# Holding back the first eight result gathers of a mixture-of-experts layer, one TensorE tile each

## The diff under test

Ahead of each of the first eight gathers GpSimd waits until TensorE has done the gate and up products of one more tile: gather n (from 0) waits for tile 71 + n, so the eighth waits for the last tile of the loop. No other work is changed.

```diff
+        BESIDE = 8
...
             pool.wait_ge(sem("H_step"), 7)
             stored((NJ1 + 1) // 2)
-            for t, k in early:
+            for n, (t, k) in enumerate(early):
+                if n < BESIDE:
+                    pool.wait_ge(sem("H_gu_ps"), NJT - BESIDE + n + 1)
                 back(t, k)
             stored((NJT + 1) // 2)
```

## The program it belongs to

```python
x = hidden_states.reshape(-1, h)
logits = jnp.einsum('th,eh->te', x, gate_w)
probs = jax.nn.softmax(logits, axis=-1)
topk_w, topk_idx = jax.lax.top_k(probs, TOP_K)
topk_w = topk_w / jnp.sum(topk_w, axis=-1, keepdims=True)
...
g = jnp.einsum('th,ehi->tei', x, w1)
u = jnp.einsum('th,ehi->tei', x, w3)
act = jax.nn.silu(g) * u
expert_out = jnp.einsum('tei,eih->teh', act, w2)
out = jnp.einsum('teh,te->th', expert_out, scores)
```

## Baseline

| | before |
|---|---|
| time, median of 3 runs (lowest to highest) | 1202.96 us (1201.38 to 1203.91) |
| profiled execution: its time / span of its trace | 1199.95 us / 1198.1 us |
| TensorE busy, share of the span | 1013.9 us, 85% |
| VectorE busy | 771.4 us, 64% |
| ScalarE busy | 521.6 us, 44% |
| GpSimd busy | 455.4 us, 38% |
| 64 gathers, busy time, and of one | 62.2 us, 972 ns |
| busy in 1100 to 1120 us: TensorE, VectorE, GpSimd | 20.00, 9.85, 13.47 us |
| busy in 1140 to 1160 us: TensorE, VectorE, GpSimd | 0.00, 7.66, 15.30 us |

### One profiled run, no edit

One profiled execution on the slowest core, in us unless ns is written; L12 is line 12 of the kernel. 1 busy time (PEld: TensorE's weight loads), 2 busy tenths in 40 slices (PEclk: granted clock), 3 DMA queues, 4 the chain that ended last, 5 costly groups with the idle time before them and its releaser, 6 DMA issues.

```text
span 1198.1 us, 20142 instructions
## 1 busy us (share of the span) xinstructions
PE 1013.9 (85%) x7349; PEld 768.1 (64%) x7349; DVE 771.4 (64%) x2093; ACT 521.6 (44%) x1278; POOL 455.4 (38%) x436
## 2 busy tenths in 40 slices
PE   4888799987898999999899999999899838999500
PEld 3666588876446754775576788888666627888400
DVE  6999833338857877972746676364899774655533
ACT  3576433234336733862625221333576563334100
POOL 0389834400064401462000010000499606555776
PEclk9899899998699999999998999999999958999855
DMA  9500154410010000001000290000123024555643
GB/s 300 217 1 2 38 163 137 126 43 1 1 51 21 2 1 19 2 15 41 1 1 1 65 275 1 1 1 1 43 90 124 2 71 139 161 163 158 187 128 113
DMA packets 59448, 87.03 MB, mean 73 GB/s; under 512 B 21315, under 2 KB 50749, under 8 KB 56541
## 3 DMA queue, kind: packets, MB, share of 16 engines
q1 hardware_dynamic: 51917, 65.48, 17.1%
q0 software_dynamic: 7440, 20.33, 6.2%
HBM read 59.03 MB, written 26.76 MB: 72 GB/s over the span
## 4 chain that ended last, share of the span: by engine, by line
PE 50%; DVE 17%; issue 16%; POOL 11%; ACT 4%; DMA 1%; SPq 0%; POOLq 0%; DVEq 0%
PE ps L1524 5%; PE ps L2852 5%; POOL pack_F L3108 5%; PE ps L923 5%; PE ps L2256 5%; PE ps L936 5%; PE ps L2866 2%; PE ps L2267 2%; DVE work L725 2%; PE ps L2334 1%; POOL work L622 1%; PE ps L2286 1%; PE ps L408 1%; PE ps L2844 1%; PE ps L2300 1%
## 5 line engine op out<-in xcount | busy, mean ns | idle before, releaser
L2199 POOL TENSOR_TENSOR work<-work 128x512 f32<-128x512 f32 x64 | 65.4, 1042 | 114.8 <-DVE work L2001 114.8
L3100 POOL DMA_INDIRECT dpack<-hall_rows,tile_idx x79 | 75.0, 950 | 86.1 <-DVE tile_idx L3009 38.4
L622 POOL TENSOR_TENSOR work<-work 128x624 f32<-128x624 f32 (+1 forms) x64 | 78.4, 1226 | 36.9 <-DVE work L726 35.8
L2852 PE MATMUL ps<-big,work 128*128 x316 | 83.6, 388 | 0.0
L2143 ACT ACTIVATE work<-ps,work 128x256 f32<-128x256 f32 x128 | 59.0, 476 | 26.0 <-DVE work L1996 26.0
L3108 POOL DMA_INDIRECT pack_F<-expert_rows,back_idx x64 | 62.2, 972 | 19.5 <-issue 19.5
L3013 DVE TENSOR_TENSOR work<-work,ps 128x128 f32<-128x128 f32 x79 | 22.9, 290 | 67.1 <-ACT work L2914 67.1
L1524 PE MATMUL ps<-work,pack_F 128*128 128x256 f32 x288 | 63.4, 379 | 0.7 <-ACT work L1586 0.7
L530 ACT COPY work<-ps 128x640 f32<-128x640 f32 x64 | 44.3, 692 | 44.2 <-PE ps L408 43.7
L304 POOL TENSOR_TENSOR hall<-hall,mask_add 128x1232 f32<-128x1232 f32 x16 | 41.6, 2619 | 56.4 <-DMA hall<-in_fside 56.4
L1524 PEld LDWEIGHTS ps<-work,pack_F 128*128 128x128 f32 x288 | 54.4, 190 | 8.1 <-ACT work L1586 0.9
(11 more groups left out here) (537 smaller groups left out, 2723.1 us busy)
## 6 DMA issues: line engine op xcount, KB each, us to landing
expert_rows<-work SPq DMA_DIRECT2D x39, 256.0 KB
masked_bias<-hall SPq DMA_DIRECT2D x8, 1232.0 KB, 5.2
dpack<-masked_bias SPq DMA_DIRECT2D x8, 1232.0 KB, 5.4
hall<-in_fside SPq DMA_DIRECT2D x8, 616.0 KB, 7.4
dpack<-in_pack_D SPq DMA_DIRECT2D x1, 4115.0 KB, 16.6
big<-in_w SPq DMA_DIRECT2D x4, 1024.0 KB, 11.6
big<-in_pack_B SPq DMA_DIRECT2D x1, 2052.0 KB, 10.5
pack_F<-in_pack_F SPq DMA_DIRECT2D x1, 2052.0 KB, 23.4
```

Source lines behind the costliest of these rows:

```text
L622: gp.tensor_tensor(p, p, A["rs"][:, k % 2, :].rearrange("p (h o) -> p h o", o=1).to_broadcast([P, HPC, SK[L]]), ALU.mult).then_inc(s("pn_r ...
L2199: nc.gpsimd.tensor_tensor(LW["p"][:, u, heads, :], LW["p"][:, u, heads, :], LW["rs"][:, u, heads].rearrange("p (h o) -> p h o", o=1).to_br ...
L2852: mm = nc.tensor.matmul(ps[:, GU_B[j % 2], 0:2 * INTER], MW["xT"][:, j % 2, c * P:(c + 1) * P], big[:, bass.ds(at + c * 2 * INTER, 2 * INT ...
L3100: gp.indirect_dma_start(out=fetched(j), out_offset=None, in_=hall_rows[:, :], in_offset=bass.IndirectOffsetOnAxis(ap=tile_idx[:, j:j + 1], ...
```

## Expected

The prediction took GpSimd's almost unbroken queue of gathers to bound the end, with no work added or removed. Gather 7 starting 4.0 us later gave 1202.96 + 4.0 = 1207.0 us, range 1204.7 to 1209.0.

## Timing with the edit

The edit hardly moved the run time (+0.28%).

| | before | after |
|---|---|---|
| time, median of 35 runs each (lowest to highest) | 1202.79 us (1197.26 to 1207.1) | 1205.53 us (1201.22 to 1214.02) |
| ratio, 95% interval | | 1.0028 (1.0017 to 1.0039) |
| profiled execution, span | 1198.1 us | 1202.3 us |
| TensorE busy | 1013.9 us | 1014.9 us |
| GpSimd busy | 455.4 us | 454.5 us |

The ratio says +3.4 us (0.0028 x 1202.8; the interval is +2.0 to +4.7 us); the two medians lie 2.7 us apart, inside that interval. Busy time hardly moved: the same work starts later.

A forecast was written before the change was run, and what follows sets the result against it.

The forecast's parts named there:

- GpSimd's queue of gathers bounds the end: End of kernel: gathers run almost back to back to 1190.76 us; for the last 65 us only they set the time.
- the release of the eighth gather sets the loss: Gather 7, released by tile 78 at 1122.82 us, starts near 1123.1 against 1119.07: 4.0 us later, 56 gathers shifting with it.
- the held gathers would follow TensorE's pace: Between gathers 0 and 7: a TensorE tile sets the step, about 1.6 us instead of 1.25.
- TensorE gains nothing: Loop beside the gathers: TensorE runs a tile each 1.63 us and isn't held up by them; faster kernel 0.02.
- up to 1.7 us of the queue behind the eighth gather might be gaps: Gather 7 to 63: 71.69 us against 70.0 of steps; gaps could leave +2.3 us, 1205.3 us; within 0.2% 0.12.

## Looking back

### Why the prediction was right

The kernel became 3.4 us slower (ratio 1.0028, interval 1.0017 to 1.0039) because the eighth gather of the experts' results now starts 4.0 us later, and behind it stand 56 more gathers that GpSimd issues without a pause and for which everything at the end waits. The forecast was 4.0 us slower, 1207.0 us; the measured median is 1205.53 us. Whether the loss is above 0.2% (2.4 us), to which the forecast gave 0.86, the runs leave open: their interval begins at +2.0 us. Point by point:

- That GpSimd's queue of gathers bounds the end: right. With the first gather alone held until the last tile, the queue started 13.3 us later (15.80 instead of 2.50 us behind the last group's first fetch) and the span ended 13.0 us later. The queue handed the delay on almost whole.
- That the release of the eighth gather sets the loss, and the seven waits before it add nothing of their own: right. With only the eighth gather held, that gather started 15.29 us behind the last group's first fetch, against 15.30 with all eight held, and the kernel took 3.6 us more than before, against 3.4. The forecast had placed it from three rows of the trace: the end of the last tile's gate and up products, 0.28 us from a TensorE end to a GpSimd start, and the old start. That gave +4.0 us; the trace has +4.03.
- That the held gathers would follow TensorE's pace of about 1.63 us a tile: right from the third on (starts at 1115.85, 1117.48 and 1119.11 us). The first started at 1113.10 us, 0.78 us after its release at 1112.32 and not 0.28, and the second followed it at the queue's own step of 1.25 us. The forecast had left out these 0.5 us, and it was luck that they did no harm: they were made up before the eighth gather. With the first gather alone held until the last tile they did show, in a start 13.3 us later where the same way of reckoning gives 12.8.
- That TensorE gains nothing: right. From the last group's first fetch to TensorE's last products are 16.00 us in the kernel before, in the changed one, and in the one with no gather beside the loop.
- That up to 1.7 us of the queue behind the eighth gather might be gaps that swallow part of the shift: these weren't gaps. GpSimd's idle time before a gather is 0.30 or 0.31 us throughout this stretch; the surplus is gathers that themselves take longer than the usual 0.95 us: nine of the 64 before (1.05 to 1.15 us), seven after (1.06 to 1.21 us). The stretch from the eighth gather to the last shrank by 0.47 us, 0.35 of it in the busy time of the gathers, and so 4.0 became 3.5 in the trace.

The slow gathers can be looked up. In the kernel before, three stand in a row, beside twelve adds that VectorE does without a break once the loop has ended, as the timelines of GpSimd and VectorE show:

```profile
1125.34 0.94 POOL L3108 DMA_INDIRECT pack_F<-expert_rows,back_idx  x1 [0.30 <-issue]
1126.59 1.15 POOL L3108 DMA_INDIRECT pack_F<-expert_rows,back_idx  x1 [0.31 <-issue]
1128.04 1.13 POOL L3108 DMA_INDIRECT pack_F<-expert_rows,back_idx  x1 [0.30 <-issue]
1129.47 1.13 POOL L3108 DMA_INDIRECT pack_F<-expert_rows,back_idx  x1 [0.30 <-issue]
...
1125.40 5.97 DVE L3053 SCALAR_TENSOR_TENSOR x<-pack_F,work,x 128x256 f32<-128x256 f32 x12
```

In the changed kernel the results of the third token tile haven't yet landed, VectorE has only eight adds to do, and one gather of this stretch is slow:

```profile
1126.27 1.10 POOL L3109 DMA_INDIRECT pack_F<-expert_rows,back_idx  x1 [0.30 <-issue]
1127.67 0.95 POOL L3109 DMA_INDIRECT pack_F<-expert_rows,back_idx  x1 [0.31 <-issue]
1128.92 0.94 POOL L3109 DMA_INDIRECT pack_F<-expert_rows,back_idx  x1 [0.30 <-issue]
...
1126.08 4.01 DVE L3054 SCALAR_TENSOR_TENSOR x<-pack_F,work,x 128x256 f32<-128x256 f32 x8
```

The Trainium skill, in "GPSIMD Engine Reference", section "8. Key points", says that GpSimd shares its interfaces to the on-chip memory with VectorE and contends with VectorE instructions that have two inputs there, as these adds have. The traces agree in part: of the gathers that overlap such adds 9 of 30 before and 7 of 31 after took over 1 us, and of the others none; most that overlap them take about 0.95 us (the first shown of the kernel before and the last two of the changed one). No run separated this cause, so it is argued and not shown, and it concerns half a microsecond.

The other possibilities were measured too. Sixteen waits for tiles already done made no difference (ratio 0.9996, 0.9978 to 1.0015; the trace +0.14 us), so the wait instructions aren't the cause. In the traces, with the last tile releasing the eighth gather the loss was 3.5 us, with it releasing the fourth 9.0 and the first 13.0: fewer waits, more time, and roughly the 1.25 us of each gather that could have been issued in the meantime (5.45 us for four and 3.99 for three, where 1.25 each makes 5.0 and 3.75).

### What to carry to other kernels

On an engine whose queue runs without a pause to the end, as GpSimd's did here, an added wait costs the difference between the moment it lets go and the moment at which the engine would have got there, and of several waits only the largest difference counts; a wait already met when the engine gets there cost nothing. Read both moments from the timeline of the kernel before, and ask first what spare time stands behind them: here there was next to none, since a gather took GpSimd 1.25 us with its step to the next, though the data lay ready. Gathers that run beside a matmul loop and take nothing from it are the cheapest ones of the whole queue; held back, they are paid for behind the loop, at 1.25 us each in this kernel.

### What the runs showed that was not expected

- The first gather pays more for its release than the others. With eight gathers held, with four and with one, gather 0 started 0.8 us after the end of the products that released it (0.78, 0.77 and 0.78 us), while a later gather started 0.27 to 0.28 us after its own release. The length of the wait is not the reason: the eighth gather, held alone for 4.32 us, started 0.27 us after its release. Gather 0 stands behind other waits, for the stores and for its index table; that these have a part in it wasn't tried.
- A gather keeps GpSimd 0.95 us but its rows land 2.8 us (median, 2.7 to 4.3 in the changed kernel) after the issue, and the final adds started 2.71 us after the last gather did (1194.99 to 1197.70 us). The Trainium skill, "Perfetto Trace Analysis", section "DMA Instruction — SWDGE (GPSIMD)", says that the profiler ends such an instruction when the descriptors have been written and not when the data have moved; the trace agrees, with 0.95 beside 2.8 us.
- The traces differ by up to 7.5 us ahead of the change (the last group's first fetch starts at 1107.80 us before, at 1115.32 with four gathers held). One place of this lies near 680 to 710 us. Each row below gives a stretch and its length, the busy time of TensorE, its weight loads, VectorE, ScalarE and GpSimd (with the number of instructions), TensorE's granted clock as a share of 2.4 GHz, the DMA share and GB/s. The kernel before:

```profile
680.00:690.00 10.00, 8.63 (x67) 7.17 (x66) 7.74 (x27) 3.62 (x7) 0.00 (x0) 1.00 0.80 226
690.00:700.00 10.00, 7.80 (x71) 6.88 (x72) 8.33 (x18) 6.13 (x11) 1.61 (x7) 1.00 1.18 287
700.00:710.00 10.00, 10.00 (x81) 8.32 (x74) 6.52 (x16) 1.22 (x3) 1.66 (x4) 1.00 1.10 359
```

and the kernel in which only the eighth gather waits:

```profile
680.00:690.00 10.00, 8.63 (x46) 7.17 (x45) 6.44 (x23) 2.76 (x6) 0.00 (x0) 0.77 0.80 224
690.00:700.00 10.00, 9.23 (x69) 8.58 (x69) 7.04 (x14) 5.10 (x9) 0.00 (x0) 0.89 1.20 291
700.00:710.00 10.00, 8.58 (x69) 6.19 (x67) 6.14 (x16) 1.89 (x4) 1.61 (x7) 0.83 1.10 355
```

  In one execution TensorE was granted the full 2.4 GHz throughout, in the other it was at 1.2 GHz for part of each stretch. Just ahead of it both were alike: from 668 to 680 us TensorE was busy for 10.83 us, at the full clock. From the start of the last products of the stage before (L2670, at 668.7 and 668.8 us) to the first of a later one (L1524, at 751.2 and 755.9 us) the second took 4.6 us longer, more than the whole effect of the change. An estimate from the rows fits: at a clock of 0.77, 0.89 and 0.83 over 10 us each, up to 5.1 us of full-speed work are missing. Why the clock fell in one execution only stays open. The times of the kernel before lean the same way: of its 23 executions beside these experiments the six with the lowest mean clock (0.924 or 0.925) took 1204.0 to 1207.3 us, the others 1196.9 to 1204.7. That is why the traces were compared from a point next to the change and not by their spans.
